# Re-ordered loads beside the last attention chunk, mixing in place, and the mixing differences on GpSimd

**Profiler page.** One profiled execution on the slowest core, in us unless ns is written; L12 is line 12 of the kernel. 1 busy time (PEld: TensorE's weight loads), 2 busy tenths in 40 slices (PEclk: granted clock), 3 DMA queues, 4 the chain that ended last, 5 costly groups with the idle time before them and its releaser, 6 DMA issues. The chain is left out here.

```text
span 1425.0 us, 23201 instructions; the slowest of 8 cores (1389.0 to 1425.0 us)
## 1 busy us (share of the span) xinstructions
PE 1113.1 (78%) x6255; PEld 503.9 (35%) x6255; DVE 745.1 (52%) x1773; ACT 552.9 (39%) x1310; POOL 272.6 (19%) x298
## 2 busy tenths in 40 slices
PE   5689989769635743958877989968999998687772
PEld 2334334323311321423333444434555554332231
DVE  5027767557837852562843566422333332276687
ACT  2326547455532622524434111134555553221112
POOL 3101111111101102022112102012222222184310
PEclk9899999889656956978998999989999999898896
DMA  9989999996893478574775999588666779799995
GB/s 144 162 113 159 127 149 148 136 136 94 125 140 76 140 116 166 153 140 92 162 177 124 170 193 191 121 260 282 236 235 234 237 229 279 272 314 327 322 336 202
DMA packets 148089, 264.30 MB, mean 185 GB/s; under 512 B 23728, under 2 KB 77744, under 8 KB 147968
## 3 DMA queue, kind: packets, MB, share of 16 engines
q0 software_dynamic: 68256, 137.07, 53.5%
q1 hardware_dynamic: 79712, 125.74, 28.7%
HBM read 267.45 MB, written 91.75 MB: 252 GB/s over the span
## 5 line engine op out<-in xcount | busy, mean ns | idle before, releaser
L1720 PE MATMUL ps<-sdw,hsr 128*128 128x512 bf16 x512 | 127.2, 413 | 39.0 <-DVE y1r L1994 37.9
L1648 PE MATMUL ps<-wxs,xT 128*128 x632 | 153.0, 386 | 5.0 <-DMA wxs<-wb_sp 4.0
L935 ACT ACTIVATE p_b<-ps_sc,mn_sb 128x128 bf16<-128x128 f32 x256 | 91.8, 363 | 139.9 <-DVE mn_sb L1155 138.7
L1493 POOL DMA_INDIRECT xr<-y1b_sp,tok x79 | 74.8, 947 | 261.3 <-PE tr L1657 197.1
L1972 DVE TENSOR_TENSOR h<-sg,ps 128x256 bf16<-128x256 bf16 x79 | 33.3, 421 | 168.1 <-ACT sg L1744 168.1
L1152 DVE COPY_PREDICATED ps_sc<-pick,ps_sc 128x256 f32<-128x256 uint32 x128 | 54.5, 426 | 99.9 <-PE ps_sc L556 99.4
L1999 DVE SCALAR_TENSOR_TENSOR y1r<-cg,wk,y1r 128x1024 f32<-128x1024 f32 x64 | 82.2, 1284 | 39.9 <-DMA cg<-ys_sp,slotu 35.8
L1648 PE MATMUL ps<-wxs,hT 128*128 x316 | 84.1, 390 | 24.0 <-DVE yb L1986 20.0
L1720 PEld LDWEIGHTS ps<-sdw,hsr 128*128 128x128 bf16 x512 | 52.6, 105 | 114.0 <-issue 65.1
L351 POOL TENSOR_TENSOR xres<-xres,outbrep 128x1024 f32<-128x1024 f32 x16 | 37.8, 2359 | 276.8 <-DMA xres<-x_own 276.8
L340 POOL DMA_DIRECT2D ring<-x_oth x56 | 39.5, 707 | 253.4 <-PE ps_pool L467 239.8
(11 more groups left out here) (231 smaller groups left out, 1938.7 us busy)
## 6 DMA issues: line engine op xcount, KB each, us to landing
ys_sp<-yb SPq DMA_DIRECT2D x79, 512.0 KB, 3.5
ring<-x_oth POOLq DMA_DIRECT2D x56, 512.0 KB, 12.9
wb_sp<-wx_in POOLq DMA_DIRECT2D x16, 768.0 KB, 11.4
wxs<-wx_in POOLq DMA_DIRECT2D x12, 768.0 KB, 42.2
xres<-x_own SPq DMA_DIRECT2D x16, 512.0 KB, 8.8
y_sp<-y1f SPq DMA_DIRECT2D x16, 512.0 KB, 3.6
hsr<-hs_sp SPq DMA_DIRECT2D x16, 512.0 KB, 15.0
y1r<-y_sp SPq DMA_DIRECT2D x16, 512.0 KB, 12.1
```

The costliest lines, as they stand in the source:

```text
L935: a = e.activation(out=p_b[:, G % 2, hh * 128:(hh + 1) * 128], in_=ps_sc[G % 2][:, hh * 256 + 128:hh * 256 + 256], func=AF.Exp, bias=mn_sb ...
L1493: e.indirect_dma_start(out=xr[i % 3][:], out_offset=None, in_=d["y1b_sp"], in_offset=bass.IndirectOffsetOnAxis(ap=tok[:, i:i + 1], axis=0) ...
L1648: m = e.matmul(out, x, wxs[at // 512][:, bass.DynSlice(off, 512)], start=start, stop=stop)
L1720: m = e.matmul(psd[T % 2][nh][:], hsr[:, T % 4, c, :], sdw[:, c, nh * 512:(nh + 1) * 512], start=(c == 0), stop=(c == 15))
```

**Old kernel.**

| what | value |
|---|---|
| median of 3 runs | 1429.63 us (1428.9 to 1435.71) |
| profiled execution, its own time | 1426.56 us |
| its span, slowest core (7) | 1425.0 us |
| spans of the 8 cores | 1389.0 to 1425.0 us |
| PE, DVE, ACT, POOL busy | 1113.1, 745.1, 552.9, 272.6 us |

**Computes.**

```python
local  = _local_attention(heads(q), heads(k), heads(v))     # window of 128 tokens
remote = softmax(rq @ rk / 8, earlier chunks only) @ rv     # 64 pooled latents
remote = remote @ rout_w + rout_b
gate   = sigmoid(local @ gl_w + remote_h @ gr_w)            # one value per head and token
mixed  = gate * local + (1.0 - gate) * remote_h
x      = layernorm(x + mixed @ out_w + out_b)
x      = layernorm(x + shared_ffn(x) + routed_ffn(x))       # 16 experts, top 4
```

**Change tried.**

1. `mixed` and `d_bf` are gone. GpSimd computes local − remote in place in `localre` (`differences`, counted by a new semaphore `dif`; `gl_mm` tells that the gate's matmuls have read local), VectorE multiplies from there and writes the mixed result into `localre`, and the output projection reads `localre`. A buffer is reloaded once the output projection has read it.
2. On GpSimd, the first `gu` load and the six casts wait until `localre` of block 1 has landed; the bias sums of tiles 0 and 1 come before them, those of tiles 2 to 5 before the second and third `gu` load; the third no longer waits for the store of block 3.
3. On SyncE, `localre` of block 0 is loaded before block 2 is stored, and the reload for block 2 comes one tile later, before the store of block 3.
4. The on-chip addresses are laid out anew so that this fits.

```diff
 gpsimd_a
+        def differences(c):
+            e.wait_ge(gl_mm, c + 1)
+            e.wait_ge(gen_act, GEN[g_ro(c, 7)][0])
+            e.wait_ge(s_lre[c % 2], 16 * (c // 2 + 1))
+            for f in range(8):
+                e.tensor_tensor(out=localre[:, c % 2, f, :], in0=localre[:, c % 2, f, :], in1=remote[:, f, :],
+                                op=OP.subtract).then_inc(dif, 1)
+
+        def load_gu(i):
+            j0, j1 = GU_GROUPS[i]
+            e.dma_start(out=k.gu[:, j0:j1]..., in_=d["gu_in"][2 * j0:2 * j1]...).then_inc(k.s_gu[i], 16)
...
         e.dma_start(out=outw[:], in_=R3(d["out_w"])).then_inc(k.s_outw, 16)
+        e.wait_ge(s_outb, 16)
+        add_bias(0)
+        add_bias(1)
+        e.wait_ge(s_lre[1], 16)
+        load_gu(0)
         for T in range(6):
             keep_bf16(T)
-        e.wait_ge(s_outb, 16)
-        for T in range(4):
+        differences(0)
+        add_bias(2)
+        add_bias(3)
+        differences(1)
+        add_bias(4)
+        add_bias(5)
+        e.wait_ge(sc_mm, 128)
+        load_gu(1)
+        e.wait_ge(pv_mm, 128)
+        load_gu(2)
+        for T in range(6, 16):
             add_bias(T)
-        e.wait_ge(sc_mm, 128)
-        for i, (j0, j1) in enumerate(GU_GROUPS[:3]):
-            if i == 1:
-                e.wait_ge(pv_mm, 128)
-            if i == 2:
-                e.wait_ge(k.s_locsp[1], 32)
-            e.dma_start(...)
-        for T in range(4, 16):
-            add_bias(T)
-            if T >= 6:
-                keep_bf16(T)
+            if T in (7, 11):
+                differences(T // 4 + 1)
+            keep_bf16(T)
 sync_a
         store(1)
-        store(2)
 ...
         def load_local(c):
             e.wait_ge(k.s_locsp[c % 2], 16 * (c // 2 + 1))
             if c >= 2:
-                e.wait_ge(mix, 8 * (c - 1))
+                e.wait_ge(out_mm, 8 * (c - 1))
 ...
         load_local(0)
-        e.wait_ge(sc_mm, 96)
-        e.wait_ge(pv_mm, 96)
+        store(2)
         e.dma_start(out=outbrep[:], in_=d["outbrep_in"]).then_inc(s_outb, 16)
+        e.wait_ge(k.s_locsp[0], 32)
         load_x(0)
         load_x(1)
         load_local(1)
         for T in range(16):
-            if T == 3:
+            if T in (3, 7):
+                load_local(T // 4 + 2)
+            if T == 4:
                 store(3)
-            if T in (2, 6):
-                load_local(T // 4 + 2)
 tensor_a
-            if s == 1:
-                m.then_inc(gz_mm, 1)
+            m.then_inc(gl_mm if s == 0 else gz_mm, 1)
 ...
-                m = e.matmul(ps_out[...][:], mixed[b % 2][:, cc, mt * 128:(mt + 1) * 128],
+                m = e.matmul(ps_out[...][:], localre[:, b % 2, cc, mt * 128:(mt + 1) * 128],
 vector_a
         def mixes(c, f0):
-            (waits for remote, localre and out_mm)
-            for f in (f0, f0 + 1):
-                e.tensor_tensor(out=d_bf[:, f % 2, :], in0=localre[:, c % 2, f, :], in1=remote[:, f, :],
-                                op=OP.subtract)
-            e.drain()
+            e.wait_ge(dif, 8 * c + f0 + 2)
             for f in (f0, f0 + 1):
...
-                                       in1=d_bf[:, f % 2, :], op0=OP.add, op1=OP.mult
+                                       in1=localre[:, c % 2, f, :], op0=OP.add, op1=OP.mult
...
-                e.tensor_tensor(out=mixed[c % 2][:, f, :], in0=pm_sb[:, f % 2, :], in1=remote[:, f, :],
+                e.tensor_tensor(out=localre[:, c % 2, f, :], in0=pm_sb[:, f % 2, :], in1=remote[:, f, :],
                                 op=OP.add).then_inc(mix, 1)
```

More of the change, by code:

```diff
@@ L148, in attention @@
     qkvw = AT("qkvw", [128, 3, 8, 1024], BF16, at(0))
-    k_bd = [AT("k_bd0", [128, 8, 2, 640], BF16, at(48)), AT("k_bd1", [128, 8, 2, 640], BF16, at(88))]
+    k_bd = [AT("k_bd0", [128, 8, 2, 640], BF16, at(48)), AT("k_bd1", [128, 8, 2, 640], BF16, at(104))]
     rqw = AT("rqw", [128, 8, 256], BF16, at(68))
[L151 to L161, removed]
+    p_b = AT("p_b", [128, 2, 256], BF16, at(74))
+    pn_b = AT("pn_b", [128, 3, 256], BF16, at(75))
+    pT_b = AT("pT_b", [128, 2, 512], BF16, at(76.5))
+    pooledlm = AT("pooledlm", [128, 512], BF16, at(78.5))
+    mn_sb, ssum, rvv = (AT(n, [128, 4, 2], F32, at(79.5) + 32 * i) for i, n in enumerate(("mn_sb", "ssum", "rvv")))
+    ring = AT("ring", [128, RN, 2, 1024], BF16, at(80))
+    q_sb = [AT("q_sb0", [128, 8, 512], BF16, at(166)), AT("q_sb1", [128, 8, 512], BF16, at(96))]
+    v_sb = [AT("v_sb0", [128, 5, 1024], BF16, at(174)), AT("v_sb1", [128, 5, 1024], BF16, at(124))]
+    local_sb = [AT("local_sb0", [128, 8, 512], BF16, at(184)), AT("local_sb1", [128, 8, 512], BF16, at(134))]
+    xfm = [AT("xfm0", [128, 8, 512], BF16, at(142)), AT("xfm1", [128, 8, 512], BF16, at(150))]
+    xown = AT("xown", [128, 4, 1024], BF16, at(158))
     rkvw = xown[:].rearrange("p a (b m) -> p (a b) m", m=512)
@@ L168, in attention @@
     remote = AT("remote", [128, 8, 512], BF16, at(32))
[L169 to L177, removed]
+    y1f = AT("y1f", [128, 2, 1024], F32, at(40))
+    outbrep = AT("outbrep", [128, 1024], F32, at(48))
+    routw = AT("routw", [128, 2, 1024], BF16, at(52))
+    lsc = AT("lsc", [128, 2, 8, 64], F32, at(56))
+    pm_sb = AT("pm_sb", [128, 2, 512], F32, at(60))
+    lpn = AT("lpn", [128, 2, 8, 64], BF16, at(64))
+    lpT = AT("lpT", [128, 2, 512], BF16, at(66))
     k.gu = AT("gu", [128, 16, 2, 8, 128], BF16, GU_OFF)
@@ L180, in attention @@
     fth = AT("fth", [128, 512], F32, GU_OFF + 52 * KB)
-    fgu = AT("fgu", [128, 512], F32, GU_OFF + 54 * KB)
+    fgu = AT("fgu", [128, 512], F32, GU_OFF + 62 * KB)
     k.y1fm = AT("y1fm", [128, 8, 2048], BF16, Y1FM_OFF)
@@ L187, in attention @@
     t["vbrep"] = AT("vbrep", [128, 1024], F32, low)
[L188 to L191, removed]
+    t["maskA0B"] = AT("maskA0B", [128, 512], BF16, at(72))
+    t["rvb"] = AT("rvb", [128, 256], F32, at(73))
+    t["pooledfm"] = AT("pooledfm", [128, 8, 64], BF16, at(70))
+    t["zpool"] = zpool = AT("zpool", [128, 64], BF16, at(79.75))
     latout = S("latout", [128, 2, 512], BF16)
@@ L255, in attention @@
     tr_mm, tr_ev = k.sem("tr_mm"), k.sem("tr_ev")
+    gl_mm, dif = k.sem("gl_mm"), k.sem("dif")
     lpv_mm, ro_mm, gz_mm, rep_mm = (k.sem(n) for n in ("lpv_mm", "ro_mm", "gz_mm", "rep_mm"))
@@ L347, in keep_bf16 @@
                         ).then_inc(k.s_wb, 16)
+        def differences(c):
[7 more added lines that the diff above has]
+            j0, j1 = GU_GROUPS[i]
+            e.dma_start(out=k.gu[:, j0:j1].rearrange("p j a b x -> p (j a) (b x)"),
+                        in_=d["gu_in"][2 * j0:2 * j1].rearrange("n p m -> p n m")).then_inc(k.s_gu[i], 16)
         def add_bias(T):
@@ L357, in gpsimd_a @@
         e.dma_start(out=outw[:], in_=R3(d["out_w"])).then_inc(k.s_outw, 16)
+        e.wait_ge(s_outb, 16)
[3 more added lines that the diff above has]
+        load_gu(0)
         for T in range(6):
             keep_bf16(T)
-        e.wait_ge(s_outb, 16)
-        for T in range(4):
-            add_bias(T)
-        e.wait_ge(sc_mm, 128)
-        for i, (j0, j1) in enumerate(GU_GROUPS[:3]):
-            if i == 1:
-                e.wait_ge(pv_mm, 128)
-            if i == 2:
-                e.wait_ge(k.s_locsp[1], 32)
-            e.dma_start(out=k.gu[:, j0:j1].rearrange("p j a b x -> p (j a) (b x)"),
-                        in_=d["gu_in"][2 * j0:2 * j1].rearrange("n p m -> p n m")).then_inc(k.s_gu[i], 16)
-        for T in range(4, 16):
-            add_bias(T)
-            if T >= 6:
-                keep_bf16(T)
+        differences(0)
[9 more added lines that the diff above has]
+        for T in range(6, 16):
+            add_bias(T)
+            if T in (7, 11):
+                differences(T // 4 + 1)
+            keep_bf16(T)
             if T >= 8:
@@ L710, in outs @@
             for cc in range(8):
-                m = e.matmul(ps_out[out_bank(T, nh)][:], mixed[b % 2][:, cc, mt * 128:(mt + 1) * 128],
+                m = e.matmul(ps_out[out_bank(T, nh)][:], localre[:, b % 2, cc, mt * 128:(mt + 1) * 128],
                              outw[:, cc, nh * 512:(nh + 1) * 512], start=(cc == 0), stop=(cc == 7))
```

**Outcome.** Change in run time: -3.2%.

The changed kernel takes 1385.38 us (median of 4 runs, 1381.83 to 1395.15) beside 1429.27 us before (1424.42 to 1435.71); ratio 0.9682, interval 0.963 to 0.9734. The prediction was 1388 us. The profiled execution took 1381.83 us; its spans are 1355.0 to 1380.3 us, core 2 the slowest.

A forecast was written before the change was run, and what follows sets the result against it. Between about 360 and 560 us two waits, not arithmetic, were taken to bound the kernel. Terms 22 + 20 + 6 - 6 + 2 make 44, less 2: 42 us gained, hence 1388 us, range 1372 to 1406.

The forecast's parts named there:

- First gap: From 408.1 us TensorE waits 21.88 us for localre of block 0; earlier load and later casts gain about 22 us.
- Second gap: VectorE waits 22.9 us for tile 4's bias sum, GpSimd standing for block 3's store; sums moved ahead gain about 20 us.
- Differences off VectorE: On the interleaved softmax path of the first two blocks, eight pairs leave VectorE for GpSimd: about 6 us gained.
- Charge for what meets: GpSimd differences holding up VectorE, and casts and first gu load beside loads of tiles 2 and 3: 6 us lost.
- Clock: TensorE idles less in the two gaps, so runs less at the low clock (0.51 and 0.57): perhaps 2 us gained.
- Slowest core: 2 us taken off the summed gain of 44 us for cores whose gaps are smaller.
- The path to a slower time: Each of 32 GpSimd differences stalls VectorE 1.2 us, moved casts delay tile loads: about 1440 us; slower given 0.02.

**Why the prediction was right, and where its steps missed.**

The change took the kernel from 1429.27 to 1385.38 us; 1388 us had been forecast, from the removal of two waits. That is the main cause: two gaps, one of 12.0 to 22.8 us in which TensorE waited for the reloaded local attention of block 0, one of 15.0 to 22.9 us in which VectorE waited for a bias sum that GpSimd had queued behind a DMA wait. Neither wait is in the trace after. That the forecast came within 3 us is partly luck, as its misses partly cancel: the gaps were read off the slowest core and are shorter on the average one, the mean of the cores' spans fell by 38.2 us only, some 6 us came in a part that the forecast had left out, and the rest of the kernel took 5.9 us longer than before, for no cause found.

- **First gap, forecast 22 us.** Right in mechanism, too high for the average core, as it was read off the slowest one: the eight cores waited 18.1 us on average (12.0 to 22.8), and the stretch up to the first gate matmul shrank by 15.4 us. Another 3.7 us came in the stretch from there to the first output sum, which went from 34.4 to 30.7 us with the moved load alone. The forecast named two means, an earlier issue and later casts; each suffices alone. With only the load moved ahead of the store in the old kernel, it landed 8.6 to 14.1 us after its issue instead of 46.9 to 58.0 us, and the kernel went from 1437.08 to 1414.0 us. With only the casts held back and the store left ahead, it landed after 14.3 to 21.5 us, and no core waited for it. Some 2.5 us are lost in the changed kernel (48.7 us for the stretch up to the gate, 46.2 with the load alone moved): two GpSimd sums now run there, and a VectorE pair that met them took 2.72 us instead of 0.42.
- **Why 57 us.** On the core that was slowest before, the load was issued 9.24 us after the casts began and behind the store of 1 MB on its own queue; the store landed after 28.3 us, the load after 57.0 us, with the DMA engines full in between. From 385 to 400 us GpSimd's queue moved 677 packets and SyncE's 678, from 400 to 415 us 653 and 655, from 415 to 428 us 492 and 491, though GpSimd's took 61 to 82% of the engines' time. The Trainium skill, "DMA: Bandwidth & Descriptors", section on queues, rings and completion order, says that each DMA engine goes round robin between its queues packet by packet. The trace agrees, with these equal counts: the load is stretched and not put off to the end, as the last of the six casts landed 14.2 us after it. Issued 2.1 us before the casts, and so ahead of the store as well, it took 8.6 to 14.1 us.
- **Second gap, forecast 20 us.** Right. With the sums of tiles 4 and 5 put back behind the weight loads and the store's wait, VectorE waited 13.1 to 14.1 us again on every core, and the kernel took 1398.19 us. The rest, 19.9 − 13.5 = about 6 us, is the store of block 3 landing sooner, after 12.9 us on average instead of 19.7. A first `gu` load that no longer runs beside it fits this, but was not tested apart; the forecast did not separate the two.
- **Differences off VectorE, forecast 6 us in the first two blocks.** Wrong place, and the right size by luck: with them back on VectorE, the stretches of blocks 0 and 1 together changed by 0.6 us and the part after them, which the forecast had left out, grew by 6.5 us. Beside the softmax, what was saved went to VectorE operations held while GpSimd subtracted: on one core two pairs took 2.22 and 3.18 us instead of 0.42 and 1.29, 3.7 us lost against 3.0 us saved in that block. Later more of the neighbours are operations that read PSUM, which ran at their usual 0.69 us; that this is why the gain came there is read from the trace and not tested apart.
- **What holds VectorE.** Held were the bfloat16 scaling in SBUF, the normalised write from float32 in SBUF, and the sum of two SBUF tensors; not held were those that read PSUM, nor the statistics over float32 in SBUF (0.69 us beside a difference). The Trainium skill, "SBUF — State Buffer", section on the two separate sides, says VectorE and GpSimd take a shared pair of ports as an exclusive lock for a whole instruction, when VectorE runs in a two-port mode, or has two SBUF inputs while GpSimd's instruction reads SBUF. The trace agrees: 3.18 us for a pair of two-input sums that take 1.29 us alone, beside 1.27 us for the pair before it, which reads PSUM.
- **Charge for what meets, forecast 6 us.** Right in size, but only part of it is what was charged. The stretch from the first output sum to the store of block 3 grew by 5.7 us. It is not the differences, as it stays 62.0 us with them on VectorE (56.8 before). Some of it is the bias sums: four GpSimd sums now fall there instead of two, and on one core with the differences on VectorE four operations that met them lost 7.2 us. Of the cores where VectorE waited for no tile there, the stretch was 60.3 to 61.3 us in the changed kernel, 57.4 to 58.4 us with the sums of tiles 4 and 5 put back behind, and 56.3 to 58.3 us before: these two sums, which the charge did not name, cost about 3 us. On the other five cores VectorE also waited 2.8 to 8.7 us for the sums of tiles 2 and 3, whose loads came late beside the casts, as the forecast had said.
- **Clock, forecast 2 us.** Not isolated. The cores' granted clock over the whole execution rose from 0.885 to 0.897 to 0.895 to 0.904, and TensorE's busy time between the `routw` load and the last output sum fell from 256.8 to 254.2 us, mean of the cores, which leaves the clock about 3 us at most there. On the core that was slowest before it rose from 0.57 to 0.90 between 500 and 550 us and fell from 0.91 to 0.56 between 463 and 500 us.
- **Slowest core, forecast 2 us less than the gain of the core that was slowest before.** The direction fits and the size says little: that core's span fell by 57.2 us (1425.0 to 1367.8), the slowest span by 44.7 us (1425.0 to 1380.3), the mean by 38.2 us (1409.1 to 1370.9). A core's span differs by more than 2 us from one execution to the next. The slowest cores before had the longest gaps.
- **The path to a slower time, each difference holding VectorE and the waits coming back elsewhere, about 1440 us.** The first half happened beside the softmax and cancelled the gain there; the second only as the short waits for tiles 2 and 3.

What stays open: the attention part became 40.9 us shorter and began 3.2 us earlier, yet the spans' mean fell by 38.2 us. From the last output sum to the end it is 664.9 us before and 670.8 us after. In the seven other profiles it is 666.2 to 672.2 us, and 671.1 us in the old kernel with only one load moved, so it isn't tied to the moved sums or differences. No experiment was made on that.

**What to carry to other kernels.**

A program that issues both weight traffic and small pieces of work on the path is a queue too: ask, for every wait in it, what is written behind. Putting back six casts cost 25 us of the path when the differences stood behind the wait that they lengthened, and about 1 us when they did not. An urgent load has to be issued before the bulk (2.1 us were enough here), or the bulk held until it has landed; one of the two is enough. Work moved to GpSimd was a gain here only behind the softmax, where more of VectorE's operations read PSUM.

**What was not expected of the hardware.**

- The same 1 MB load landed after 14.1 us when issued 2 us before 4.5 MB of casting transfers, and after 57.0 us when issued 9 us after they began and behind a store of 1 MB. Meanwhile the two queues moved the same number of packets.
- One GpSimd sum of 1024 float32 columns (2.34 us) made 2.43 us out of a VectorE pair of 0.42 us. Core 1, with the differences on VectorE:

```profile
433.01 2.34 POOL L355 TENSOR_TENSOR xres<-xres,outbrep 128x1024 f32<-128x1024 f32 x1 [48.70 <-DMA xres<-x_own]
...
433.14 2.43 DVE L1173 TENSOR_SCALAR pn_b<-p_b,rvv 128x128 bf16<-128x128 bf16 x2
435.49 0.41 DVE L1186 TENSOR_TENSOR pT_b<-ps_bt,sides 128x512 bf16<-128x512 bf16 x1
```

- A GpSimd difference of 128x512 bfloat16 took 1.21 us on average on core 2 (1139 to 1612 ns), as had been estimated from half a float32 sum of twice the columns, so the narrower type brought it nothing.
